# Routing of the second experts, chunk by chunk inside the second attention's order

**Profile.** How to read it: one execution, slowest core, us unless ns; L and a number is a source line. 1 busy time by engine, 2 the same in 40 slices (tenths; PEclk the granted TensorE clock), 3 DMA queues, 4 the chain that set the end, 5 groups by cost and what they waited for, 6 DMA issues and landing times.

```text
span 1908.8 us, 36380 instructions
## 1 busy us (share of the span) xinstructions
PE 1408.3 (74%) x13280; PEld 925.6 (48%) x13280; DVE 1132.1 (59%) x3620; ACT 687.7 (36%) x1119; POOL 676.2 (35%) x966
## 2 busy tenths in 40 slices
PE   4587878788787878788435999377787784866880
PEld 2343434343344434344334666266666673665760
DVE  4576677767677667765353444366666574344555
ACT  1144445444444445445210334133333331113662
POOL 2022221323222221312106133355555562554662
PEclk9599999999999999999655999667767675556995
DMA  4645346371645446270421011111111112002324
GB/s 94 97 77 90 58 59 108 47 118 24 99 65 85 65 58 110 42 120 7 139 104 61 24 34 39 51 35 36 36 36 30 30 32 85 35 31 74 89 79 135
DMA packets 77427, 125.87 MB, mean 66 GB/s; under 512 B 17120, under 2 KB 49639, under 8 KB 76356
## 3 DMA queue, kind: packets, MB, share of 16 engines
q1 hardware_dynamic: 68532, 109.29, 30.0%
q0 software_dynamic: 7616, 13.78, 2.2%
q10 hardware_dynamic: 1104, 0.48, 0.1%
HBM read 30.69 MB, written 20.07 MB: 27 GB/s over the span
## 4 chain that ended last, share of the span: by engine, by line
PE 42%; DVE 26%; issue 9%; DMA 6%; POOL 6%; ACT 5%; SPq 4%; DVEq 1%; POOLq 0%; ACTq 0%
PE S L392 5%; PE A L421 5%; DVE first L588 4%; PE S L869 4%; SPq L330 4%; PE S L403 3%; PE S L384 3%; DVE S L593 3%; PE S L166 2%; PE A L1246 2%; DMA Kp<-rck 2%; DVE mx L1389 2%; DVE tB L570 2%; PE S L1235 2%; DMA Qp<-mT 2%
## 5 line engine op out<-in xcount | busy, mean ns | idle before, releaser
L495 ACT ACTIVATE P<-S 128x1024 f32<-128x1024 f32 (+3 forms) x384 | 309.7, 809 | 403.0 <-PE S L403 399.2
L662 POOL TENSOR_SCALAR_AFFINE_SELECT P<-P 128x256 f32<-128x256 f32 (+1 forms) x256 | 114.7, 449 | 546.8 <-ACT P L495 546.8
L392 PE MATMUL S<-Kp,Qp 120*128 120x512 f32 (+3 forms) x768 | 240.7, 399 | 76.5 <-DMA Kp<-rck 47.5
L403 PE MATMUL S<-Qp,Kp 121*128 121x512 f32 (+3 forms) x768 | 238.1, 394 | 72.4 <-DVE first L588 24.4
L593 DVE CUSTOM_DVE_ANT_0 S<-S,later 128x512 f32<-128x512 f32 (+3 forms) x512 | 239.6, 514 | 66.9 <-PE S L392 66.0
L392 PEld LDWEIGHTS S<-Kp,Qp 120*128 120x128 f32 x768 | 130.6, 201 | 217.2 <-issue 86.8
L588 DVE TENSOR_REDUCE first<-S 128x2 f32<-128x1024 f32 x128 | 156.6, 1223 | 115.6 <-PE S L392 115.1
L403 PEld LDWEIGHTS S<-Qp,Kp 121*128 121x128 f32 x768 | 133.5, 197 | 152.3 <-DVE first L588 46.8
L421 PE MATMUL A<-P,V 128*9 128x512 f32 (+3 forms) x1536 | 180.5, 518 | 3.7 <-POOL P L662 3.7
L1321 ACT ACTIVATE pr<-sc 128x1024 f32<-128x1024 f32 x32 | 34.3, 1072 | 200.0 <-DVE sc L1390 200.0
L1896 POOL DMA_INDIRECT yq<-yq,id x71 | 69.5, 979 | 51.9 <-DVE yq L1849 37.3
(11 more groups left out here) (314 smaller groups left out, 2824.9 us busy)
## 6 DMA issues: line engine op xcount, KB each, us to landing
Qp<-rcq SPq DMA_DIRECT2D x64, 256.0 KB
Kp<-rck SPq DMA_DIRECT2D x64, 256.0 KB
Qp<-rcq SPq DMA_DIRECT2D x64, 128.0 KB
Kp<-rck SPq DMA_DIRECT2D x64, 128.0 KB
xq<-xq SPq DMA_DIRECT2D x71, 72.0 KB, 1.8
yb<-yq SPq DMA_DIRECT2D x8, 528.0 KB, 3.9
Qp<-cq SPq DMA_DIRECT2D x64, 64.0 KB
Kp<-ck SPq DMA_DIRECT2D x64, 64.0 KB
```

Of the source, the lines that this page charges most:

```text
L392: ins = te.matmul(S[s][:, 512 * h:512 * h + n], Q[0:120, h, 128 * qt:128 * qt + 128], K[0:120, h, 512 * part:512 * part + n], start=True, ...
L403: ins = te.matmul(S[s][:, 512 * h + c:512 * h + 512], K[0:121, h, 128 * kb:128 * kb + 128], Q[0:121, h, 512 * qh + c:512 * qh + 512], star ...
L495: se.activation(k.P[(w.n - 1) % NP0][:, :, c:512], S[s][:].rearrange("p (j k) -> p j k", j=2)[:, :, c:512], ACT.Exp, scale=SCALE0).then_in ...
L662: ge.affine_select(P[:, :, start:c + 128], P[:, :, start:c + 128], [[0, 2], [1, wide]], ALU.is_ge, 0.0, base=start - c, channel_multiplier ...
```

**Starting point.**

| what | us |
|---|---|
| time, median of 3 runs (1899.28 to 1910.41) | 1903.26 |
| the profiled execution's own time | 1910.57 |
| span of the profiled execution | 1908.8 |
| busy in the span: TensorE (PE) / VectorE (DVE) | 1408.3 / 1132.1 |
| busy in the span: ScalarE (ACT) / GpSimd (POOL) | 687.7 / 676.2 |

**Reference program.**

```python
x = x + L0_attn(layernorm(x)); x = x + L0_ffn(layernorm(x))
x = x + L1_attn(layernorm(x))            # scores only at offsets 0..32, 48, 64, 96, 128, 192; ends in flat * gate @ Wout.T + bout
...
# L1_ffn, on the layer's normalised rows, which it also takes as its residual:
residual = x
xn = (x - mu) * rsqrt(var + EPS) * ln_gamma + ln_beta
abel_out = gelu(xn @ abel_w + abel_b)
logits = xn @ moe_gate_w + moe_gate_b
topw, topi = top_k(logits, 2); topw = softmax(topw)
...
moe_out = sum of the two chosen experts' outputs by topw, then @ expm(gens[i]) for three i
gate = sigmoid(concatenate([abel_out, moe_out]) @ gc_w + gc_b)
return residual + abel_out * (1 - gate) + moe_out * gate
```

**Modification.** The items of routing go to a class `Route1`, whose buffers exist from the start of the program. Each chunk's routing is a generator of twelve pieces; it is queued when the attention's `wo1` of that chunk has been put on the list, and each turn of the attention's loop takes up to three pieces of it. What is left when the loop ends goes to the start of the second experts' list, ahead of `tiles`, between the four `fold` items. `ab` (the `abel` matmul) moves into the loop over expert tiles, one chunk in eight turns; `nT` is kept for all rows for it. The first norm's result is no longer kept: `pre` works it out again from two columns, `s1` and `s0`. There are three pairs of `n2` in place of four, a `send` issues two transfers and not four, and ten small loads move to the attention's first chunk. The attention's output bias `bo` is added by four more matmuls of one row in each `wo1`, in place of a GpSimd addition. Engine code of the routing items is moved with few changes.

```diff
+class Route1:
+    loads = ("cols", "mw", "mb", "iota", "ones1", "tri", "one", "base", "first", "idt")
...
+    def chunk(self, o, c):
+        o.add("ln1", c, 0)
+        self.norm[c, 0] = o.add("ln2", c, 0).n
+        yield
+        o.add("ln3", c, 0)
+        o.add("ln1", c, 1)
+        self.norm[c, 1] = o.add("ln2", c, 1).n
+        yield
+        o.add("ln3", c, 1)
+        o.add("nT", c, ring="S")
+        yield
+        self.slot["lg1", c] = o.add("lg1", c, ring="A").slot
+        yield
+        o.add("top", c)
+        yield
+        self.slot["rank", c] = o.add("rank", c, ring="A").slot
+        yield
+        o.add("pos", c)
+        yield
+        for j in range(4):
+            o.add("send", c, j)
+            yield
+
+    def step(self):
+        while self.todo and next(self.todo[0], 0) == 0:
+            self.todo.pop(0)
...
 # Attn1.order
             o.add("wo1", c, ring="S")
+            self.r.todo.append(self.r.chunk(o, c))
...
                 o.add("av", t - 3, ring="A")
                 if (t - 3) % 4 == 3:
                     tails.append(tail((t - 3) // 4))
+            self.r.step()
             if 0 <= t - 2 < NT:
                 o.add("pt", t - 2, ring="S")
             if t < NT:
                 o.add("sc", t, ring="S")
                 o.add("lo", t, ring="A")
+            self.r.step()
...
             if t < NT and 4 * (c + 2) + i < NT:
                 o.add("add", 4 * (c + 2) + i)
+            self.r.step()
...
 # attn1_tensor, wo1
             pe.wait_ge(p.done("aT1"), w.n)
+            pe.wait_ge(p.sem("d_r1"), R1_LOADS)
             for j in range(4):
                 c = slice(128 * j, 128 * j + 128)
-                ins = te.matmul(S[s][:, c], k.ga[:, c], one.wt["uo"][:], start=True, stop=True)
+                te.matmul(S[s][:, c], k.ga[:, c], one.wt["uo"][:], start=True, stop=False)
+                ins = te.matmul(S[s][:, c], k.r.small["ones1"][:], one.wt["bo"][0:1, :], start=False, stop=True)
...
 # attn1_gpsimd
-        elif w.kind == "xT1":
-            c = w.at[0]
-            xc = p.x[:, 4 * c:4 * c + 4, :]
-            pool.wait_ge(p.sem("v_xn"), 2 * B + w.n)
-            ge.tensor_tensor(xc, xc, one.wt["bo"][:, None, :].broadcast_to([128, 4, 128]), ALU.add).then_inc(p.sem("g_bo").h, 1)
...
 # Ffn1.order
-        for c in range(-2, NC1):
-            step(c)
+        for n in range(4):
+            self.r.step()
+        for n in range(4):
+            o.add("fold", n, ring="S")
+            self.r.step()
+        while self.r.todo:
+            self.r.step()
         o.add("tiles")
         for t in range(NE1 + 4):
...
-            if t % 2 and t // 2 < NT:
-                o.add("pre", t // 2)
+            if t % 8 == 1 and t // 8 < NC1:
+                o.add("ab", t // 8, ring="S")
+            if t >= 4 and t % 2 == 0 and (t - 4) // 2 < NT:
+                o.add("pre", (t - 4) // 2)
...
 # ffn1_vector, ahead of the items and in pre
+    dve.wait_ge(p.sem("d_f1"), 16 * len(k.loads))
...
-            dve.then(ve.tensor_tensor(x[:, n, :], x[:, n, :], k.n1[:, n, :], ALU.add))
+            dve.then(ve.tensor_scalar(x[:, n, :], x[:, n, :], k.r.s1[:, n:n + 1], k.r.s0[:, n:n + 1], ALU.mult, ALU.add))
+            dve.wait_ge(p.done("ab"), n // G + 1)
```

More of the change, by code:

```diff
@@ L1077, in ffn0_gpsimd, with __init__, sb @@
         pool.wait_ge(p.sem(f"d_ys{i}"), 16 * len(range(i, NE, 4)))
+CAP, RW, YW = B * T + 128, 144, 132
+NE1 = 2 * NT + 7
+G, NC1 = 4, 8
+ROUTE = ("nT", "lg1", "top", "rank", "pos", "send")
+class Route1:
+    loads = ("cols", "mw", "mb", "iota", "ones1", "tri", "one", "base", "first", "idt")
+    def __init__(self, p, st):
+        def sb(name, shape, dt=F32):
+            return p.sb(st, name, shape, dt)
+        self.xq = p.nc.dram_tensor("xq", (8 * CAP + 128, RW), F32, kind="Internal").ap()
+        shapes = (("cols", 3), ("mw", 8), ("mb", 8), ("iota", 8), ("tri", 128), ("one", 128), ("base", 8), ("first", 8))
+        self.small = {n: sb(n + "1", [128, w]) for n, w in shapes}
+        self.small["ones1"], self.small["idt"] = sb("ones1", [1, 128]), sb("idt", [128, 32, 2])
+        self.n1 = [sb(f"n1{i}", [128, G, 128]) for i in range(2)]
+        self.s0, self.s1 = sb("s0", [128, NT]), sb("s1", [128, NT])
+        self.n2 = [[sb(f"n2{q}{h}", [128, G, RW]) for h in range(2)] for q in range(3)]
+        self.nT = sb("nT", [128, B * T])
+        self.lg, self.m8 = sb("lg1", [128, G, 8]), sb("m81", [128, G, 8])
+        self.i8, self.fi = sb("i81", [128, G, 8], U32), sb("fi1", [128, G, 2])
+        self.dd = sb("dd", [128, NT])
+        self.o0, self.o1, self.oh = (sb(n, [128, G, 8]) for n in ("o0", "o1", "ohs"))
+        self.pa, self.m0, self.m1 = (sb(n, [128, G, 8]) for n in ("pa", "m0", "m1"))
+        self.posf, self.posu = sb("posf", [128, 2, G]), [sb(f"posu{q}", [128, 2, G], U32) for q in range(3)]
+        self.slot, self.norm, self.todo = {}, {}, []
+        self.stats, self.mv, self.rs = sb("stats1", [128, G, 6]), sb("mv1", [128, G, 2]), sb("rs1", [128, G])
+        self.half, self.sem = p.half, p.sem
+    def chunk(self, o, c):
[23 more added lines that the diff above has]
+            self.todo.pop(0)
@@ new lines, in routing, with route1_sync, route1_tensor @@
+def routing(w):
+    return w.kind in ROUTE or w.kind in ("ln1", "ln2", "ln3") and len(w.at) == 2
+def route1_sync(p, k, ye):
+    for n in k.loads:
+        ye.dma_start(k.small[n][:], p.a[n]).then_inc(p.sem("d_r1").h, 16)
+R1_LOADS = 16 * len(Route1.loads)
+def route1_tensor(p, k, pe, te, w):
+    s = w.slot
+    if w.kind == "nT":
+        c = w.at[0]
+        pe.wait_ge(p.sem("v_n2"), c + 1)
+        turn_over(te, p, p.S[s], k.n2[c % 3][0][:, :, 0:128], G).then_inc(p.made("nT").h, 1)
+    elif w.kind == "lg1":
+        at = 512 * w.at[0]
+        pe.wait_ge(p.done("nT"), w.n)
+        for i in range(G):
+            ins = te.matmul(p.A[s][:, 8 * i:8 * i + 8], k.nT[:, at + 128 * i:at + 128 * i + 128], k.small["mw"][:], start=True, stop=True)
+        ins.then_inc(p.made("lg1").h, 1)
+    elif w.kind == "rank":
+        A = p.A[s]
+        pe.wait_ge(p.sem("v_oh"), w.n)
+        oh = k.oh[:].rearrange("p n e -> p (n e)")
+        te.matmul(A[:, 0:8 * G], k.small["tri"][:], oh, start=True, stop=False)
+        for d in range(1, G):
+            te.matmul(A[:, 8 * d:8 * G], k.small["one"][:], oh[:, 0:8 * (G - d)], start=False, stop=(d == G - 1))
+        for i in range(G):
+            ins = te.matmul(A[:, 64:72], k.small["one"][:], oh[:, 8 * i:8 * i + 8], start=(i == 0), stop=(i == G - 1))
+        ins.then_inc(p.made("rank").h, 1)
@@ new lines, in route1_scalar @@
+def route1_scalar(p, k, act, se, w):
+    if w.kind == "nT":
+        c = w.at[0]
+        cols = k.small["cols"]
+        act.wait_ge(p.sem("v_n2"), c + 1)
+        se.activation(k.n2[c % 3][1][:, :, 0:128], k.n2[c % 3][0][:, :, 0:128], ACT.Copy).then_inc(p.sem("a_n2").h, 1)
+        act.wait_ge(p.made("nT"), w.n)
+        act.wait_ge(p.sem("d_r1"), R1_LOADS)
+        se.activation(k.nT[:, 512 * c:512 * c + 512], p.S[w.slot][:, 0:512], ACT.Identity, bias=cols[:, 2:3], scale=cols[:, 1:2]).then_inc(p.done("nT").h, 1)
@@ new lines, in route1_vector @@
+def route1_vector(p, k, dve, ve, w):
+    x, sm = p.x, k.small
+    if w.kind == "ln1":
+        c, which = w.at
+        if which == 0:
+            dve.wait_ge(p.done("wo1"), c + 1)
+            ln_stats(k, dve, ve, x[:, G * c:G * c + G, :], G)
+        else:
+            dve.wait_ge(p.sem("v_n1"), c + 1)
+            ln_stats(k, dve, ve, k.n1[c % 2], G)
+    elif w.kind == "ln2":
+        ln_mean(k, dve, ve, G)
+    elif w.kind == "ln3":
+        c, which = w.at
+        dve.wait_ge(p.sem("v_mean"), k.norm[c, which])
+        dve.wait_ge(p.sem("g_rstd"), k.norm[c, which])
+        if which == 0:
+            if c > 1:
+                dve.wait_ge(p.sem("v_n2"), c - 1)
+            ve.scalar_tensor_tensor(k.s0[:, G * c:G * c + G], k.mv[:, 0:G, 0], -1.0, k.rs[:, 0:G], ALU.mult, ALU.mult)
+            ve.tensor_scalar(k.s1[:, G * c:G * c + G], k.rs[:, 0:G], 1.0, None, ALU.add)
+            ln_apply(k, ve, k.n1[c % 2], x[:, G * c:G * c + G, :], range(G)).then_inc(p.sem("v_n1").h, 1)
+        else:
+            n2 = k.n2[c % 3]
+            if c == 0:
+                dve.wait_ge(p.sem("d_r1"), R1_LOADS)
+            if c > 2:
+                dve.wait_ge(p.sem(f"d_xq{c % 3}"), 32 * G * (c // 3))
+            else:
+                for h in range(2):
+                    ins = ve.memset(n2[h][:, :, 128:RW], 0.0)
+                dve.then(ins)
+            for h in range(2):
+                ve.tensor_copy(n2[h][:, :, 128], sm["idt"][:, G * c:G * c + G, h])
+            ln_apply(k, ve, n2[0][:, :, 0:128], k.n1[c % 2], range(G)).then_inc(p.sem("v_n2").h, 1)
+    elif w.kind == "top":
+        c = w.at[0]
+        dve.wait_ge(p.made("lg1"), c + 1)
+        ve.tensor_tensor(k.lg[:], p.A[k.slot["lg1", c]][:, 0:8 * G].rearrange("p (n e) -> p n e", e=8),
```

(125 more changed lines are left out.)

58 lines of the change are left out of this document (removed).

**Estimate beforehand.** Routing was taken as a serial chain of hand-overs with no engine full, and the attention as having slack for it. 93 us saved less 62 paid back gave about 31 us faster, 1872 us, range 1832 to 1910 us.

**After the run.** Change in run time: +2.0%.

The changed kernel took 1943.15 us (median of 10 runs, 1934.22 to 1956.21) against 1905.05 us (median of 10, 1899.28 to 1910.71): a ratio of 1.0203, 95% interval 1.0171 to 1.0236. It is slower by 38 us where 31 us less was forecast. The profiled execution took 1931.71 us, at the low end of its runs, with a span of 1929.9 us.

A forecast was written before the change was run, and what follows sets the result against it.

The forecast's parts named there:

- The gain: Stretch from the attention's last output matmul to the first expert tile load: 75 us in place of 168, 93 us saved.
- the step that failed: Second attention: routing's work fits the slack of some 45 us per chunk, costing 7 us a chunk, 50 us for seven.
- The bias: Attention, TensorE: bias matmuls counted within some 8 us of added work a chunk, with no price of their own.
- Hand-overs: Attention: full work plus waits at six hand-overs, about 15 us a chunk, 105 us, near 1927 us; slower chance 0.17.
- The drain: End of the attention: no term of its own, seven chunks charged at 7 us each.
- The loop: Loop over expert tiles: abel matmuls move in where TensorE is busy 48 of 60 us, 12 us more.

**Why the prediction was wrong.**

The measured outcome is 1943.15 us against 1905.05 us before, 2.0% slower (1.7 to 2.4%). Its main cause: the second attention, into whose turns seven chunks of routing were put, grew by 126 us, from 361.9 to 488.1 us, and so gave back more than the 118 us that the shorter stretch behind it won; the loop over expert tiles lost another 24 us, nearly all of it to the abel matmuls.

- *The gain.* The prediction put the stretch from the attention's end to the first tile at 75 us in place of 168, 93 us saved. Right in kind and too small by a quarter: 47.0 in place of 165.4 us, 118 us saved. The way from the last rank matmuls to the first tile was priced at 17 us and took 17.6 us; the loads took 15 us, the folds 7 us and what was left of the last chunk's chain 7 us. The prediction gave these three no prices of their own, so which of them it had too high is not known.
- *The attention: the step that failed.* The term that failed is the 50 us charged to the attention, 7 us a chunk; it measured 126 us. The prediction read TensorE busy 44 us of 60, VectorE 38, GpSimd 35, called the idle time slack ("so the work fits"), and reckoned with some 8 us more work a chunk on each of the first two. The work was nearer 10.8 us a routed chunk on each, but that is the smaller part of the miss. In the steady turns a chunk grew by 15.6 us (302.3 against 224.2 us for five), and the last two chunks by 45 us together. The prediction had itself seen that the chain alternates between TensorE and VectorE, but did not draw from it that the idle time of each is for a good part the time in which the other works: in a gap of TensorE of 8.9 us, VectorE was busy nearly throughout. On TensorE's list the 126 us are 76 us more work and 50 us more idle time; had there been slack, the idle time would have shrunk. Instead TensorE stood idle 58 us ahead of the turns of routing's second norm, and saved some waits elsewhere. Two runs put work on one engine alone: 33.3 us of matmuls more on TensorE made the attention 26.2 us longer, 64.1 us more on VectorE made it 38.1 us longer. The change put 75.7 us on TensorE and 75.3 us on VectorE (busy time in the attention). At those rates, 0.79 and 0.59, an estimate gives 60 and 44 us: 104 of the 126 us. The rates are rough: the added work stood at routing's own hand-overs and lengthened these too, and for the run with the bias on GpSimd again they would give some 26 us (26.3 us less on TensorE, 9.7 us less on VectorE), where the attention became 17.8 us shorter. The remaining 20 us or so were not isolated; GpSimd's 56 us more, and the places of the items are in it. TensorE's own waits for GpSimd's products grew only from 16.2 to 19.1 us. How much of the 126 us is the work itself, and how much the waits at routing's hand-overs, no run separates.
- *The bias.* It was counted among the matmuls of a chunk, but moving it from GpSimd to TensorE was a loss of its own: with the bias on GpSimd again, the kernel took 1922.98 us, and the attention was 17.8 us shorter. Part of that came by VectorE, whose norm ran faster then (the section on the hardware tells why).
- *Hand-overs.* They were the reason given for a slower outcome (waits at six hand-overs, 105 us, 1927 us), and that price was the nearer one, if still below the 126 us. Their place in the list is only part of it: with the same items set two or three steps later, so that the 8.9 us wait of TensorE went, the attention became only 12.8 us shorter, because most of the wait turned up elsewhere.
- *The drain.* The prediction reckoned seven equal chunks. At the end of the attention there is little other work to lie beside routing: the last two chunks took 77.2 in place of 32.5 us, and TensorE was idle there for a third of the time, 18.7 of the 26.8 us ahead of the turns of routing's second norm.
- *The loop.* Twelve us were forecast for the abel matmuls, on the reading that TensorE had idle time there. Each of the eight items holds the loop for its whole 3.3 us, 26 us by that count, and the loop grew by 24.4 us. With these items ahead of the loop it took 116.8 us, but the stretch in front of it grew by 22 us: at a granted clock of 0.55 there, and with idle time of TensorE to fill, the same matmuls cost about what they cost in the loop at 0.92.

With three edits at once (bias on GpSimd, routing two or three steps later, abel items ahead of the loop) the kernel took 1911.89 us, still 0.4% slower than before (0.2 to 0.7%). The stretch behind the attention was 165 us before the change; now the attention is 100 us longer and 71 us are left behind it. Whether a third order inside the attention would win was not tried.

**What to carry to other kernels.**

Two engines that are busy 79% and 62% of a stretch, as here before the change, may leave little room: if each waits for the other in every turn, their idle times are largely each other's work. Here, in the changed kernel, a us added to either cost 0.6 to 0.8 us, with the work added at routing's own hand-overs. Before moving work into such a stretch, look at what ends each idle time; if it is the other engine and not a load or a far-off result, charge the greater part of the work, on both engines, and ask which turns have nothing to overlap with. The advice that follows, which no run here tested: move a dependent chain only to a place where an engine waits for something that the chain does not lengthen.

**What the hardware showed that was not expected.**

**A matmul with one row of weights costs as much as one with 128 rows.** In the attention, the 32 additions of the bias (64 instructions of 1x128 weights) kept TensorE busy 23.67 us, the 32 matmuls with 128 rows of weights beside them 22.31 us; before the change, without the bias, the latter took 14.93 us. With the bias on GpSimd again the latter took 14.10 us, and TensorE was busy 26.3 us less: a small addition that takes GpSimd 1.3 us a chunk cost TensorE 3.3 us a chunk.

**VectorE's norm was slowed by GpSimd running beside it.** The same 28 instructions of the attention, before the change:

```profile
L155 DVE TENSOR_SCALAR xn<-x,mv,rs 128x128 f32<-128x128 f32 x28 | 7.8, 341 | 0.0
```

and after it, with the second norm's apply behind them (busy us, mean ns of one):

```profile
L155 DVE TENSOR_SCALAR xn<-x,mv,rs 128x128 f32<-128x128 f32 x28 | 18.3, 711 | 0.0
...
L155 DVE TENSOR_SCALAR n<-n,mv,rs 128x128 f32<-128x128 f32 x28 | 14.0, 557 | 0.0
...
L155 DVE TENSOR_SCALAR n<-x,mv,rs 128x128 f32<-128x128 f32 x28 | 7.8, 340 | 0.0
```

One of them took up to 1433 ns. While the slow ones ran, GpSimd had products under way (prod from 1448.67 us, lt from 1450.74 us, beside the `xn` instructions from 1449.54 to 1452.21 us); before the change GpSimd stood waiting for `xn` at that place, in order to add the bias. With the bias on GpSimd again it waited there once more, and the 28 `xn` instructions took 331 to 342 ns. With all three edits at once GpSimd had `lt` and `ls` under way beside `xn` although the bias was its own, and they took 666 ns on average: it is the work beside them that counts. The extra 17 us (10.5 for `xn` and, against the 7.8 us of the last line, 6.2 for the second norm) are part of VectorE's growth. The Trainium skill, "GPSIMD Engine Reference", section "Specifications", says that GpSimd's SBUF interfaces are shared with VectorE, and that they contend with VectorE instructions in a two-port mode or with two SBUF inputs; the trace agrees that VectorE is slowed, with 711 ns in place of 341 ns, but whether these instructions ran in that mode no run shows.

**The clock follows the gaps.** Of TensorE's two clock levels, 1.2 and 2.4 GHz, the lower (0.50) was granted in the 8.89 us gap and stayed through the matmuls behind it until 1470 us, with TensorE busy 18.6 of 20.2 us; from 1470 to 1475 us it was 0.95. Ten `lo` matmuls at the lower level, from 1460.15 us, took 2.31 us; those of a later turn of the same chunk, from 1488.68 us at 1.00, took 1.26 us. The 4.20 us gap before the change went the same way, with 0.50 in the gap and until 1430 us. The Trainium skill, "TensorE: Matmul & The Clock Gate", part 1, describes an engine that falls from 2.4 to 1.2 GHz when idle; the rows agree. Over the attention the granted clock was 0.65 in place of 0.70. The price of that was small: the matmuls that the attention had before, those of the output projection left out, were busy 293 us in place of 287 us, added up line by line.
